# Attention scores of two key blocks merged into one 128-wide window

### Which function is being tuned?

```python
# x: (2, 512, 512); 32 query heads, 8 key/value heads, head size 128, window 128
h = layernorm(x)
q, k, v = rope(h @ wq), rope(h @ wk), h @ wv
scores = einsum('bqhgd,bshd->bhgqs', q, k) * 128 ** -0.5
allowed = (j <= i) & (j > i - 128)
attn = softmax(where(allowed, scores, lowest))
x = x + einsum('bhgqs,bshd->bqhgd', attn, v).reshape(...) @ wo
y = layernorm(x)
x = x + y @ W_base.T + b_base + moe(y)   # 8 experts of rank 16, gated
```

### Which lines change?

In each row of a query block exactly one of the columns n of the two key blocks lies in the window: the own block's for n <= row, the block's before otherwise. Two predicated copies put both into one tile of 128 columns. Minimum, exponential, sum, normalisation and transposition are done on 128 columns. P times V becomes P^T times the values of the block before, plus P^T masked to the own keys times the difference of both blocks' values; GpSimd makes the masked parts and, once for each pair of groups and batch, the difference. VectorE normalises in place of ScalarE and GpSimd. The tile of the rotated queries has two buffers, the key's cosine table goes, and P times V of a block is placed one slot later, between the halves of the query projection. The order of instructions on VectorE and ScalarE changes.

```diff
-        rope_cos = sb("rope_cos", [P, SEQ])
+        v_raw = sb("v_raw", [P, QB, 2 * D])
+        v_hi = sb("v_hi", [P, BATCH, QB - 1, 2 * D], F32R)
+        v_lo = sb("v_lo", [P, BATCH, QB - 1, 2 * D], F32R)
+        vd_hi = sb("vd_hi", [P, BATCH, QB - 1, 2 * D], F32R)
+        vd_lo = sb("vd_lo", [P, BATCH, QB - 1, 2 * D], F32R)
+        rope_cos = sb("rope_cos", [P, 2, SEQ])
...
+        window = sb("window", [P, QB, P])
+        probs = sb("probs", [P, 2, QB, PER_GROUP, P])
+        zT_hi = sb("zT_hi", [P, PER_GROUP * P], F32R)
+        zT_lo = sb("zT_lo", [P, PER_GROUP * P], F32R)
...
             def transpose_probs(at):
                 w, i = divmod(at, QB)
-                pe.wait_ge(probs_a_ready if i < 2 else probs_b_ready, (w + 1) * PER_GROUP)
-                wait(pe, low_taken, at)
+                pe.wait_ge(probs_ready, (w + 1) * PER_GROUP)
+                wait(pe, zT_lo_ready, at)
                 for h in range(PER_GROUP):
-                    own = slice(0, P) if i == 0 else slice(P, 2 * P)
-                    mm = nc.tensor.transpose(tl_bank[:, tok(h)], probs[:, w % 2, i, h, own], eye_sb[:, :])
-                mm.then_inc(low_done, 1)
-                if i == 0:
-                    return
-                wait(pe, up_taken, upper_before(at))
-                for h in range(PER_GROUP):
-                    mm = nc.tensor.transpose(tu_bank[:, tok(h)], probs[:, w % 2, i, h, 0:P], eye_sb[:, :])
-                mm.then_inc(up_done, 1)
+                    mm = nc.tensor.transpose(tz_bank[:, tok(h)], probs[:, w % 2, i, h, :], eye_sb[:, :])
+                mm.then_inc(zT_done, 1)
 
             def probs_v(at):
+
+
                 w, i = divmod(at, QB)
                 t, g = batch_of(w), group_of(w)
                 mine = slice(g % 2 * D, (g % 2 + 1) * D)
+                before = max(i - 1, 0)
                 wait(pe, oT_lo_ready, at)
-                pe.wait_ge(proj_taken, TURN["v", (g // 2 * 4 + t, i // 2)] + 1)
-                pe.wait_ge(low_taken, at + 1)
-                v = (v_hi[:, t, i, mine], v_lo[:, t, i, mine])
-                mm = three(pv_bank[:, :], v, (low_hi[:, :], low_lo[:, :]), True, i == 0)
+                pe.wait_ge(proj_taken, TURN["v", (g // 2 * 4 + t, before // 2)] + 1)
+                pe.wait_ge(zT_lo_ready, at + 1)
+                v = (v_hi[:, t, before, mine], v_lo[:, t, before, mine])
+                mm = three(pv_bank[:, :], v, (zT_hi[:, :], zT_lo[:, :]), True, i == 0)
                 if i:
-                    pe.wait_ge(up_taken, upper_before(at + 1))
-                    v = (v_hi[:, t, i - 1, mine], v_lo[:, t, i - 1, mine])
-                    mm = three(pv_bank[:, :], v, (up_hi[:, :], up_lo[:, :]), False, True)
+                    pe.wait_ge(vd_lo_ready, g // 2 * 2 + t + 1)
+                    pe.wait_ge(own_ready, masked_before(at + 1))
+                    v = (vd_hi[:, t, i - 1, mine], vd_lo[:, t, i - 1, mine])
+                    mm = three(pv_bank[:, :], v, (own_hi[:, :], own_lo[:, :]), False, True)
                 mm.then_inc(pv_done, 1)
 
...
                 if s + 1 < SLOTS:
-                    project_heads("q", s + 1)
+                    project_heads("q", s + 1, (0, 1))
+                if s >= 5:
+                    probs_v(s - 5)
+                if s + 1 < SLOTS:
+                    project_heads("q", s + 1, (2, 3))
                 if 4 <= s < SLOTS + 4:
                     transpose_probs(s - 4)
                 if s < SLOTS:
                     scores(s)
+                if SLOTS <= s < SLOTS + 4:
+                    down_and_gate(s - SLOTS)
+                if SLOTS - 2 <= s < SLOTS + 4:
+                    transpose_y(s - SLOTS + 2)
                 if s >= 5:
                     out_projection(s - 5)
-                if 4 <= s < SLOTS + 4:
-                    probs_v(s - 4)
                 if s < SLOTS:
                     for kind, number in side_projections(s):
                         if kind == "k":
                             project_heads("k", number)
                         else:
                             project_values(*number)
-                if SLOTS <= s < SLOTS + 4:
-                    down_and_gate(s - SLOTS)
-                if SLOTS - 2 <= s < SLOTS + 4:
-                    transpose_y(s - SLOTS + 2)
...
             def v_split(u, part):
+                src = pj_bank[TURN["v", (u, part)] % 2]
                 act.wait_ge(proj_done, TURN["v", (u, part)] + 1)
-                copy(v_hi[:, batch_of(u), 2 * part:2 * part + 2, :].rearrange("p a n -> p (a n)"),
-                     pj_bank[TURN["v", (u, part)] % 2][:, :]).then_inc(v_hi_ready, 1)
+                wait(act, vd_lo_ready, V_TURN["v", (u, part)] // 2)
+                copy(v_raw[:, 2 * part:2 * part + 2, :].rearrange("p a n -> p (a n)"), src[:, :])
+                if part == 0:
+                    copy(v_hi[:, batch_of(u), 0:2, :].rearrange("p a n -> p (a n)"), src[:, :]).then_inc(v_hi_ready, 1)
+                else:
+                    copy(v_hi[:, batch_of(u), 2, :], src[:, 0:2 * D]).then_inc(v_hi_ready, 1)
+
+            def vd_split(n):
+                t = n % BATCH
+                act.wait_ge(v_diff_ready, n + 1)
+                copy(vd_hi[:, t, :, :], v_raw[:, 1:QB, :]).then_inc(vd_hi_ready, 1)
 
             def exp_pair(s, p):
                 u, j = unit_of(s), s % PER_GROUP
-                act.wait_ge(scores_masked, 2 * s + p + 1)
+                act.wait_ge(row_min_ready, 2 * s + p + 1)
                 for i in (2 * p, 2 * p + 1):
-                    e = probs[:, u % 2, i, j, 0:P if i == 0 else 2 * P]
-                    last = nc.scalar.activation(e, e, ACT.Exp, bias=row_min[:, s % SMALL, i:i + 1], scale=-1.0,
+                    last = nc.scalar.activation(probs[:, u % 2, i, j, :], window[:, i, :], ACT.Exp,
+                                                bias=row_min[:, s % SMALL, i:i + 1], scale=-1.0,
                                                 accum_out=row_sum[:, s % SMALL, i:i + 1])
                 last.then_inc(exp_done, 1)
 
-            def normalise(s):
-                u, j = unit_of(s), s % PER_GROUP
-                act.wait_ge(inv_ready, s + 1)
-                for i in range(2):
-                    e = probs[:, u % 2, i, j, 0:P if i == 0 else 2 * P]
-                    last = nc.scalar.activation(e, e, ACT.Copy, scale=inv_sum[:, s % SMALL, i:i + 1])
-                last.then_inc(probs_a_ready, 1)
-
-            def pT_split(at):
-                act.wait_ge(low_done, at + 1)
+            def zT_split(at):
+                act.wait_ge(zT_done, at + 1)
                 wait(act, pv_done, at)
-                copy(low_hi[:, :], tl_bank[:, :]).then_inc(low_hi_ready, 1)
-                if at % QB:
-                    act.wait_ge(up_done, upper_before(at + 1))
-                    copy(up_hi[:, :], tu_bank[:, :]).then_inc(up_hi_ready, 1)
+                copy(zT_hi[:, :], tz_bank[:, :]).then_inc(zT_hi_ready, 1)
 
...
-            def normalise(s):
-                u, j = unit_of(s), s % PER_GROUP
-                pool.wait_ge(inv_ready, s + 1)
-                e = probs[:, u % 2, 2:4, j, :]
-                inv = inv_sum[:, s % SMALL, 2:4].unsqueeze(2).to_broadcast([P, 2, 2 * P])
-                nc.gpsimd.tensor_tensor(e, e, inv, ALU.mult).then_inc(probs_b_ready, 1)
+            def v_diff(n):
+                pool.wait_ge(v_hi_ready, 2 * n + 2)
+                pool.wait_ge(proj_taken, TURN["v", (n // BATCH * 4 + n % BATCH, 1)] + 1)
+                for i in (3, 2, 1):
+                    last = nc.gpsimd.tensor_tensor(v_raw[:, i, :], v_raw[:, i, :], v_raw[:, i - 1, :], ALU.subtract)
+                last.then_inc(v_diff_ready, 1)
+
+            def vd_low(n):
+                t = n % BATCH
+                pool.wait_ge(vd_hi_ready, n + 1)
+                nc.gpsimd.tensor_tensor(vd_lo[:, t, :, :], v_raw[:, 1:QB, :], f32(vd_hi[:, t, :, :]), ALU.subtract)\
+                    .then_inc(vd_lo_ready, 1)
+
+            def own_parts(at):
+                if at % QB == 0:
+                    return
+                keys = own_keys[:, :].unsqueeze(1).to_broadcast([P, PER_GROUP, P])
+                pool.wait_ge(zT_hi_ready, at + 1)
+                nc.gpsimd.tensor_tensor(own_hi[:, :].rearrange("p (h q) -> p h q", h=PER_GROUP),
+                                        f32(zT_hi[:, :]).rearrange("p (h q) -> p h q", h=PER_GROUP), keys, ALU.mult)
+                pool.wait_ge(zT_lo_ready, at + 1)
+                nc.gpsimd.tensor_tensor(own_lo[:, :].rearrange("p (h q) -> p h q", h=PER_GROUP),
+                                        f32(zT_lo[:, :]).rearrange("p (h q) -> p h q", h=PER_GROUP), keys, ALU.mult)\
+                    .then_inc(own_ready, 1)
 
...
             def q_cos(s):
                 dve.wait_ge(q_swapped, s + 1)
-                wait(dve, scores_done, 2 * s - 1)
-                TT(rope_cos[:, :], pj_bank[TURN["q", s] % 2][:, :], cos_sb[:, :], ALU.mult).then_inc(proj_taken, 1)
```

(218 more changed lines are left out.)

8 lines of the change are left out of this document (removed).

### What did one profiled run look like?

The page is one execution under the profiler, slowest core; times in us unless marked ns, Lnnn a source line. Parts: engine busy times, 40 slices in busy tenths (PEclk is TensorE's granted clock), DMA queues, the critical chain, the costliest instruction groups (busy, mean ns, idle before and its releaser), DMA issues.

```text
span 742.3 us, 11449 instructions
## 1 busy us (share of the span) xinstructions
PE 712.6 (96%) x3872; PEld 608.0 (82%) x3872; DVE 488.2 (66%) x1222; ACT 478.3 (64%) x1185; POOL 288.6 (39%) x260
## 2 busy tenths in 40 slices
PE   7797999999999999999999999999999999989887
PEld 5686888888888888888888888888888888868665
DVE  6765666767576576777566676766765767688742
ACT  2686677767666677767666677776676677774200
POOL 6653425343332435343333435342424334344300
PEclk8998999999999999999999999999999999999989
DMA  7212011111011002110101111101011101000011
GB/s 252 57 30 71 15 30 51 36 42 30 15 30 44 15 30 57 29 44 29 30 15 42 28 45 33 52 18 30 28 30 29 30 15 57 30 1 1 0 44 71
DMA packets 15609, 28.47 MB, mean 38 GB/s; under 512 B 1856, under 2 KB 2112, under 8 KB 15552
## 3 DMA queue, kind: packets, MB, share of 16 engines
q1 hardware_dynamic: 15552, 27.75, 12.6%
HBM read 25.64 MB, written 2.10 MB: 37 GB/s over the span
## 4 chain that ended last, share of the span: by engine, by line
PE 86%; ACT 5%; DVE 4%; POOL 3%; issue 1%; DMA 1%; SPq 0%; ACTq 0%; DVEq 0%
PE pj L349 11%; PE pj L347 11%; PE pj L348 11%; PE ob L347 8%; PE ob L348 7%; PE ob L349 7%; PE pv L347 4%; PE pv L349 4%; PE pv L348 4%; PE tl L430 3%; PE sc L347 3%; PE sc L348 2%; PE sc L349 2%; PE tu L436 2%; POOL wo_lo L747 2%; PE sc L416 2%
## 5 line engine op out<-in xcount | busy, mean ns | idle before, releaser
L644 ACT ACTIVATE probs<-probs,row_min 128x256 f32<-128x256 f32 (+1 forms) x256 | 120.4, 472 | 89.1 <-DVE row_min L879 88.9
L775 POOL TENSOR_TENSOR probs<-probs,inv_sum 128x512 f32<-128x512 f32 x64 | 87.3, 1363 | 164.5 <-DVE inv_sum L886 164.5
L861 DVE TENSOR_TENSOR rope_cos<-pj,cos_sb 128x512 f32<-128x512 f32 x64 | 44.3, 692 | 132.7 <-PE sc L349 101.5
L584 ACT ACTIVATE rope_sin<-pj 64x512 f32<-64x512 f32 x128 | 75.9, 593 | 48.6 <-PE pj L349 47.6
L347 PE MATMUL ob<-wo_hi,oT_hi 128*128 128x512 f32 x256 | 102.5, 400 | 2.0 <-POOL wo_lo L747 2.0
L348 PE MATMUL ob<-wo_lo,oT_hi 128*128 128x512 f32 x256 | 101.1, 395 | 0.0
L347 PE MATMUL pj<-xT_hi,wq_hi 128*128 128x512 f32 x256 | 100.1, 391 | 0.5 <-POOL wq_lo L747 0.5
L349 PE MATMUL ob<-wo_hi,oT_lo 128*128 128x512 f32 x256 | 100.3, 392 | 0.0
L349 PE MATMUL pj<-xT_hi,wq_lo 128*128 128x512 f32 x256 | 100.0, 390 | 0.0
L348 PE MATMUL pj<-xT_lo,wq_hi 128*128 128x512 f32 x256 | 99.8, 390 | 0.0
L879 DVE CUSTOM_DVE_ANT_0 probs<-sc,band_sb 128x256 f32<-128x256 f32 (+1 forms) x256 | 84.1, 385 | 0.0
(11 more groups left out here) (189 smaller groups left out, 1777.5 us busy)
## 6 DMA issues: line engine op xcount, KB each, us to landing
raw<-in_wq SPq DMA_DIRECT2D x32, 256.0 KB, 2.6
raw<-in_wo SPq DMA_DIRECT2D x32, 256.0 KB, 2.7
resid<-in_x SPq DMA_DIRECT2D x8, 256.0 KB, 6.0
raw<-in_wk SPq DMA_DIRECT2D x8, 256.0 KB, 2.6
raw<-in_wv SPq DMA_DIRECT2D x8, 256.0 KB, 2.6
layer_out<-probs SPq DMA_DIRECT2D x8, 256.0 KB, 2.0
raw<-in_w_base SPq DMA_DIRECT2D x4, 256.0 KB, 3.5
ag_sb<-in_a_gate SPq DMA_DIRECT2D x1, 274.0 KB, 5.4
```

Of the source, the lines that this page charges most:

```text
L584: return nc.scalar.activation(dst, src, ACT.Copy)
L644: last = nc.scalar.activation(e, e, ACT.Exp, bias=row_min[:, s % SMALL, i:i + 1], scale=-1.0, accum_out=row_sum[:, s % SMALL, i:i + 1])
L775: nc.gpsimd.tensor_tensor(e, e, inv, ALU.mult).then_inc(probs_b_ready, 1)
L861: TT(rope_cos[:, :], pj_bank[TURN["q", s] % 2][:, :], cos_sb[:, :], ALU.mult).then_inc(proj_taken, 1)
```

### How long did it take before?

| | |
|---|---|
| median of 3 runs | 745.31 us (744.57 to 746.79) |
| profiled execution, its time and its span | 744.07 us, 742.3 us |
| TensorE matmul busy | 712.6 us (96%) |
| VectorE busy | 488.2 us (66%) |
| ScalarE busy | 478.3 us (64%) |
| GpSimd busy | 288.6 us (39%) |

### What happened to the run time?

The kernel now needs 1.2% more time.

The change makes the kernel slower: 754.61 us (754.39 to 754.81) against 746.05 us of the kernel before beside it, a ratio of 1.0118 with a 95% interval of 1.0099 to 1.0136. The profiled execution has a span of 753.0 us, against 742.3 us before.

A forecast was written before the change was run, and what follows sets the result against it. TensorE was taken to set the time, with VectorE's new work fitting beside it. Transposes leaving TensorE save 21 us, new waits give 2 to 3 us back: 727 us forecast, range 717 to 739.

The forecast's parts named there:

- one set of four transposes: TensorE, second set of transposes in each of 48 blocks: leaves the stream at about 0.44 us a set, 21 us in all.
- copies and minima: VectorE, four predicated copies and two minima a slot: each priced at 0.42 us, like the 256-wide pass.
- slow predicated copies: Copies from PSUM cost twice the assumed, delaying normalisation or q's low part: 29 us lost, about 753 us; slower given 0.08.
- the multiplication by the reciprocal sums: VectorE, one 512-wide multiplication a slot for the normalisation: priced at 0.69 us.
- VectorE at 80% of the span: VectorE's busy time grows from 488 us to at most about 590, some 80% of the span.
- GpSimd, still far from full: GpSimd trades 87 us of normalisation for two products on 48 blocks, some 130 us, and stays far from full.
- new waits: TensorE, mainly where every fourth slot transposes right after the last normalisation, and in the tail: 2 to 3 us given back.

### Why was the prediction wrong?

The main cause: in the changed kernel VectorE multiplies by the reciprocal sums with both operands in SBUF just when GpSimd works in SBUF, and stands still until GpSimd's instruction has ended. The multiplication takes 1305 ns on average instead of 690, TensorE waits for it at the first block of every unit, and the 14 slots between the start and the tail that end with such a block became 19.5 us longer, nearly as much as the 44 others became shorter (21.2 us). With nothing changed but the reciprocal sums moved to PSUM, the kernel took 733.55 us in place of 754.61, the multiplication 687 ns, and the 14 slots gave 18.2 of the 19.5 us back.

- That one set of four transposes occupies TensorE for 0.44 us, and that 48 of them are worth 21 us: the price is right, 0.43 us in most slots that lost a set. That the 44 slots beside the 14 became just 21.23 us shorter is in part luck: 44 sets are 19 us, some 4 us came from waits for GpSimd's low part of the output weights that went as well, and the last two slots grew.
- That copies and minima cost 0.42 us each: right, 0.44 and 0.41 us. The forecast named slow predicated copies as the way to a slower kernel, at about 753 us; that mechanism was not the one, though its consequence, a late normalisation, was. That its time is near the measured one is luck: it had the loss in each of 64 slots, and it fell into 14 slots, the tail and the start.
- That the multiplication by the reciprocal sums costs 0.69 us: this is the term that was mis-sized. The price came from rows whose instructions read one operand from PSUM and one from SBUF. 23 of the 64 multiplications had no GpSimd instruction beside them and took 0.69 us, the 41 others 1.65 us on average. The Trainium skill, "SBUF — State Buffer", section "Who interferes with whom", says that a VectorE instruction with two SBUF inputs contends with a GpSimd instruction that reads SBUF, that the ports which the two share are an exclusive lock, so that the order of issue decides who blocks, and that with at most one SBUF input (outside the two-port modes) there is no contention. The trace agrees: 1.65 us beside GpSimd; GpSimd's small copy 0.76 us when it came second and 0.29 us when it met no such multiplication; 687 ns with one SBUF input.
- That VectorE at 80% of the span has room: wrong as an argument. The sum was close (590 us forecast, 586.8 measured), but by luck: 59 us of the measured busy time are the standing still, which the forecast did not have. The share is a mean over slots of 8 and of 11 us. In a short one before a unit's first block VectorE ran almost without a pause, one normalisation to the next in 8.7 us, while TensorE, without the wait, needs 8.6 us from scores to scores there. Of the 8.7 us 1.4 were standing still; without them it is an estimated 7.2 us, so that the work as priced had room, and the collisions took it.
- That GpSimd, still far from full, costs nothing: wrong for the same reason. Its load (49%) is not what counts, but the moments. ScalarE's splits of weights and keys stand close behind the exponentials that release the normalisation, so GpSimd's work on these parts begins together with it.
- That new waits take back 2 to 3 us: they took 19.5 us in the slots, 9.2 us in the tail and 3.2 us in the start. The place was named (every fourth slot, and the tail), the size was off by a factor of more than ten. Of the tail 4.9 us went back when the transposes of y were put behind the output projection again; the other 4.3 us go with waits of the output projection for P times V in the same slot, which no run tested alone.

The length of VectorE's pass counts too. With the row minima left out and both operands still in SBUF, the kernel took 747.74 us: VectorE's busy time fell by 21.1 us and the 14 slots by 5.1 us. Moving the sums to PSUM took 39.9 us and 18.2 us. How much a collision costs beyond the time that it adds to the pass is not shown.

With the sums in PSUM and the y transposes back in their old place the kernel took 729.01 us, inside the range that was forecast for the change. What stays open is the start: the first transposes wait 6.50 us, against 3.46 us before, and 5.5 us of that stay when the collision is gone. The differences of the values are made just then; nothing was run on it.

### What carries over to other kernels?

When work moves to VectorE, look for the operands that it reads: two in SBUF beside a busy GpSimd can mean a wait of up to GpSimd's whole instruction (here up to 2.34 us for a multiplication of 0.69), and an idle corner of PSUM for the smaller operand ended it in all 64 cases. Judge an engine's room in the shortest slot (here 8.7 us of VectorE, 1.4 of them standing still, against 8.6 of TensorE), not by its share of the span. When an order is shifted to give one hand-over more time, look at the tail, where the work that filled the gap is missing.

### What did the hardware show that was not expected?

The wait was already in the trace of the kernel before, hidden in a mean. The low part of q has two operands in SBUF and a mean of 732 ns, but single ones, beside GpSimd, took far longer; VectorE's and GpSimd's timelines at the start:

```profile
28.90 1.75 DVE L871 TENSOR_TENSOR q_lo<-rope_cos,q_hi 128x512 fp32r<-128x512 f32 x1 [1.19 <-POOL band_sb L789]
...
35.69 1.10 DVE L871 TENSOR_TENSOR q_lo<-rope_cos,q_hi 128x512 fp32r<-128x512 f32 x1 [0.57 <-ACT q_hi L584]
```

```profile
28.84 1.26 POOL L747 TENSOR_TENSOR wv_lo<-raw,wv_hi 128x512 fp32r<-128x512 f32 x1
...
35.20 1.04 POOL L775 TENSOR_TENSOR probs<-probs,inv_sum 128x512 f32<-128x512 f32 x1 [2.17 <-DVE inv_sum L886]
```

The second began at 35.69 while GpSimd worked until 36.24, and took 1.10 us. In 42 later slots the low part of q began first: it took 0.69 us, and GpSimd's normalisation right behind it 1.52 to 1.53 us instead of 1.04 to 1.06. A predicated copy of 256 columns from PSUM with a mask in SBUF took 443 ns, of 128 columns 294 ns, and did not lengthen beside GpSimd: all 128 copies of the first kind lie between 432 and 453 ns.
